# A macaron layer on one core: FFN experts unrolled with one ranking pass and a transposed compaction, and the first head group's rows loaded from GpSimd's queue

## The diff under test

FFN: the hardware loops of experts and of counting rounds are written out. The two ranking passes become one: strictly-greater and equal members are ranked side by side in a 512-wide tile, column sums are copied by ScalarE and added through two constant matrices, and a place is the rank of a greater member, or the sum of both for a tie, or out of range. Tiles are laid out expert by chunk, so that places and slot values are made for expert 0 alone first (`places(0, 1)`, `values_of(0)`) and for the others later. The compaction takes the slot values as the stationary operand and the one-hot as the moving one; one more matmul with a constant map turns its result into token number and gate. ScalarE prepares most of the values during the counting, normalises seven of eight blocks, and casts the upper part of the gathered rows. Indices have four buffers instead of two.

Attention: the loads of the first head group are issued by GpSimd with their own semaphore; the tail of the QKV part has another order on SP, ScalarE and VectorE.

```diff
 # one ranking pass (TensorE)
-                pe.matmul(turn[1][:, 0:NC * E], ones[:, :], gt..., start=True, stop=True)
-                ranks(rank, eq, s["eq_ranked"])          # 32 matmuls
-                pe.wait_ge(s["sel_ready"], START + 1)
-                ranks(rank, sel, s["sel_ranked"])        # 32 matmuls
+                for n in range(4):
+                    if n == 2:
+                        pe.wait_ge(s["masks_ready"], START + 2)
+                    m = pe.matmul(totalp[:, n * P:(n + 1) * P], members[:, n * P:(n + 1) * P], ones[:, :],
+                                  start=True, stop=True)
+                m.then_inc(s["totals_ready"], 1)
+                pe.matmul(rank[:, :], before[:, :], members[:, :], start=True, stop=False)
+                pe.wait_ge(s["totals_copied"], START + 1)
+                for n in range(4):
+                    m = pe.matmul(rank[:, n * P:(n + 1) * P], totals[:, n, :], earlier[:, :], start=False,
+                                  stop=False)
+                    if n >= 2:
+                        m = pe.matmul(rank[:, n * P:(n + 1) * P], totals[:, n - 2, :], mates[:, :], start=False,
+                                      stop=(n == 3))
 # compaction (TensorE)
-                        m = pe.matmul(slots[:, 0:SC * NV], hot[:, r, c, :],
-                                      mv[:, bass.ds(c * E + e, 1), :, :].rearrange("p o a v -> p (o a v)"),
+                        m = pe.matmul(slots[0:SC * NV, P:2 * P], mv[:, e, c, :, :].rearrange("p a v -> p (a v)"),
+                                      hot[:, e % 2, c, :], start=(c == 0), stop=(c == NC - 1))
+                def slot_values(e):
+                    pe.matmul(slots[:, 0:2 * SC], flat[:, :], slot_map[:, :], start=True, stop=True
+                              ).then_inc(s["slots_ready"], 1)
 # VectorE
+                def values_of(e):
+                    v, hi = vals[:, e, :, :], hi_f[:, e, :].unsqueeze(2).to_broadcast([P, NC, NV])
+                    for a in range(SC):
+                        m = dve.scalar_tensor_tensor(mv[:, e, :, a, :], hi, float(a), v, ALU.is_equal, ALU.mult)
+                dve.wait_ge(s["ranked"], START + 1)
+                places(0, 1)
+                values_of(0)
+                one_hot(0, 0)
+                one_hot(0, 1)
+                copy_slots(0)
+                slot_numbers(0)
+                places(1, E)
+                values_of(1)
+                one_hot(1, 0)
+                one_hot(1, 1)
+                copy_slots(1)
+                slot_numbers(1)
+                split_w1(0)
+                values_of(2)
+                split_gathered(0)
+                split_w2(0)
 # ScalarE
+                    for blk in (2 * part, 2 * part + 1):
+                        if blk == DVE_BLOCK:
+                            continue
+                        for c in range(blk * CPB, (blk + 1) * CPB):
+                            act.activation(xn[:, c, :], X[:, c, :], ACT.Identity, ...)
+                def gathered_upper(e):
+                    for k in range(KC):
+                        act.copy(xg_upper[:, k, :], turn[k][:, :]).then_inc(s["xT_hi"], 1)
 # attention, GpSimd
+                k_ones(pool, 0, first_rows)
+                for r in range(2):
+                    pool.wait_ge(stored[r], START + 2 * 16 * QB // 2)
+                    pool.wait_ge(m_stored[r], START + 16 * QB // 2)
+                load_group(pool, 0, first_rows)
 # attention, SP
-                for i in range(NB):
+                for i in range(NB - 1):
                     ...
                     store(i)
                     if i > 0:
                         store_m(i - 1)
-                    if i == QB + 1:
-                        k_ones(0)
-                        ...
-                        load_group(0)
+                store_m(NB - 2)
                 store_m(NB - 1)
+                store(NB - 1)
 # attention, ScalarE
                 shifts(NB - 2)
                 square(NB - 1)
+                shifts(NB - 1)
                 upper(NB - 1)
-                shifts(NB - 1)
 # attention, VectorE
-                for i in range(NB + 1):
+                for i in range(NB):
                     ...
+                    if i > 1:
+                        maxima(i - 2)
+                    multiply(i)
                     ...
+                maxima(NB - 2)
                 maxima(NB - 1)
                 ...                                       # the bound, up to wide_ready
+                rests(NB - 1)
 # attention, TensorE
-                pe.wait_ge(s["shifts_final"], START + 1)
+                    pe.wait_ge(s["shifts_final"], START + 1)   # only where the bound is exceeded
+                    if n == 0:
+                        pe.wait_ge(first_rows, 16 * (ROW_LOADS + ONES_LOADS))
```

More of the change, by code:

```diff
@@ L162 @@
 _at = 0
-for _name, _n in (("ident", P), ("same", P), ("before", P), ("iota", P), ("chunk", NC), ("row", 1),
-                  ("digits", 3 * (DIGITS + 1)), ("marks", 3 * DIGITS), ("causal", P), ("heads", 32)):
+for _name, _n in (("ident", P), ("same", P), ("chunk", NC), ("row", 1), ("digits", 3 * (DIGITS + 1)),
+                  ("marks", 3 * DIGITS), ("slot_map", 2 * SC),
+                  ("before", P), ("iota", P), ("causal", P), ("earlier", P), ("mates", P), ("heads", 32)):
     COLS[_name] = (_at, _at + _n)
@@ L167, with slot_map @@
 NCONST = _at
+NKEPT = COLS["before"][0]
+def slot_map():
+    m = np.zeros((P, 2 * SC), np.float32)
+    for a in range(SC):
+        m[a * NV:(a + 1) * NV, a] = (P, 1.0, 0.0, 0.0, 0.0)
+        m[a * NV:(a + 1) * NV, SC + a] = (0.0, 0.0, 0.5, 0.5, 0.5)
+    return m
 def constants():
@@ L188, in constants @@
     put("heads", p[:, None] % H == np.arange(32)[None])
+    mate = p[:, None] // NC == p[None] // NC
+    put("earlier", mate & (p[:, None] < p[None]))
+    put("mates", mate)
+    put("slot_map", slot_map())
     put("causal", np.where(p[None] > p[:, None], -1e30, 0.0))
@@ L250, in ffn @@
     nc = core.nc
-    ident, same, before, ones, iota, digit_marks, digits_i = (
-        const[k] for k in ("ident", "same", "before", "ones", "iota", "digit_marks", "digits_i"))
-    x_loaded = [core.sem("x_loaded", "sp") for _ in range(PARTS)]
+    ident, same, before, ones, iota, digit_marks, digits_i, earlier, mates, slot_map = (
+        const[k] for k in ("ident", "same", "before", "ones", "iota", "digit_marks", "digits_i", "earlier", "mates",
+                           "slot_map"))
+    NIDX = 4
+    x_loaded = [core.sem("x_loaded", "sp") for _ in range(NB)]
     wp_loaded = core.sem("wproj_loaded", "sp")
@@ L292, in ffn @@
         spread = sb("spread", [P, P])
[L293 to L302, removed]
+        thr = sb("thr", [P, E])
+        per = sb("probs_by_expert", [P, E, NC])
+        rem = sb("rem", [P, E, NC])
+        vals = sb("vals", [P, E, NC, NV], BF16)
+        member = sb("members", [P, 2, E, NC], BF16)
+        below = sb("below", [P, E, NC], BF16)
+        totals = sb("totals", [P, 4, P], BF16)
+        kept, place = sb("kept_ranks", [P, 2, E, NC]), sb("place", [P, E, NC])
+        pos_i, hi_i, lo_i = (sb(n, [P, E, NC], I32) for n in ("pos_i", "hi_i", "lo_i"))
+        hi_f, lo_f = sb("hi_f", [P, E, NC]), sb("lo_f", [P, E, NC], BF16)
+        mv = sb("mv", [P, E, NC, SC, NV], BF16)
+        hot = core.over("hot", xT, [P, 2, NC, P], BF16)
+        flat = sb("flat_slots", [P, P])
         room = sb("weights", [P, NC, C])
@@ L332, in ffn @@
         lgTp, lgp = ps[2:4], ps[6:8]
-        rank, slots = ps[3], ps[2]
+        rank, totalp, slots = ps[3], ps[4], ps[2]
         hps, ops = ps[3:6], ps[6:8]
-        def spread_values(eng, a):
-            return eng.tensor_tensor(mv[:, :, a, :], vals[:, :, :],
-                                     hot_hi[:, a, :].unsqueeze(2).to_broadcast([P, NC * E, NV]), ALU.mult)
+        BIG = float(2 * N)
+        DVE_BLOCK = NB - 2
+        act_blocks = [b for b in range(NB) if b != DVE_BLOCK]
         with nc.Block() as block:
@@ L346, in _ @@
                 sp.wait_ge(s["ws_padded"], START + 1)
-                sp.dma_start(ws[:, :, 0:E], w["ws"].rearrange("(k p) e -> p k e", p=P)).then_inc(ws_loaded, 16)
[L348 to L352, removed]
+                if x_dram is not None:
+                    for blk in range(NB):
+                        sp.dma_start(X[:, blk * CPB:(blk + 1) * CPB, :],
+                                     x_dram[blk * BLK:(blk + 1) * BLK, :].rearrange("(c p) d -> p c d", p=P)
+                                     ).then_inc(x_loaded[blk], 16)
+                sp.dma_start(ws[:, :, 0:E], w["ws"].rearrange("(k p) e -> p k e", p=P)).then_inc(ws_loaded, 16)
                 def load_y(blk):
@@ L393, in _ @@
                 for e in range(2):
[L394 to L403, removed]
+                    load_w1(e)
+                    load_w2(e)
+                for e in range(2, E):
+                    sp.wait_ge(s["h_ready"], START + FC * (e - 1))
```

(205 more changed lines are left out.)

333 lines of the change are left out of this document (147 added, 186 removed).

## The computation

```python
x = x + 0.5 * ffn(layernorm(x))        # x: 2 x 2048 x 256
x = x + attention(layernorm(x))        # 16 heads of 16, causal, rotary positions
x = x + 0.5 * ffn(layernorm(x))

def ffn(x):                            # N = 4096 tokens, E = 8 experts, k = N / E = 512
    route_prob = softmax(xf @ Ws + bs).T
    route_vals, routes = top_k(route_prob, k)          # each expert picks its 512 tokens
    xin = xf[routes]
    h = gelu(einsum('ekd,edf->ekf', xin, W1) + b1)     # f = 1024
    out = (einsum('ekf,efd->ekd', h, W2) + b2) * route_vals
    return zeros.at[routes].add(out)
```

## The kernel as it stood

| | |
|---|---|
| time, median of 3 runs (lowest to highest) | 1437.27 us (1435.55 to 1439.28) |
| profiled execution: its own time, its span | 1439.22 us, 1437.3 us |
| TensorE matmul busy (PE) | 1149.3 us, 80% of the span |
| ScalarE (ACT), VectorE (DVE), GpSimd (POOL) busy | 861.2, 769.0, 360.5 us |
| instructions | 21824 |

### One profiled run, no edit

One profiled execution on the slowest core, in us unless ns is written; L12 is line 12 of the kernel. 1 busy time (PEld: TensorE's weight loads), 2 busy tenths in 40 slices (PEclk: granted clock), 3 DMA queues, 4 the chain that ended last, 5 costly groups with the idle time before them and its releaser, 6 DMA issues. The chain is left out here.

```text
span 1437.3 us, 21824 instructions
## 1 busy us (share of the span) xinstructions
PE 1149.3 (80%) x7692; PEld 688.4 (48%) x7692; DVE 769.0 (54%) x1448; ACT 861.2 (60%) x1142; POOL 360.5 (25%) x409
## 2 busy tenths in 40 slices
PE   3323999996559829999999999999958333999996
PEld 2222898895325413333333333333326222898895
DVE  6577777772578812343331313332228577777772
ACT  3301644542249729999999999999933301544542
POOL 0004366453100001212121212212100004466453
PEclk9655999998779958999999999999979655999998
DMA  7801444432626789070734437170034701444432
GB/s 234 276 0 30 110 107 120 109 85 26 194 73 222 183 191 184 8 97 14 95 44 62 64 41 90 19 98 11 9 108 139 263 1 29 110 107 120 108 85 27
DMA packets 87669, 139.99 MB, mean 97 GB/s; under 512 B 9088, under 2 KB 63232, under 8 KB 84224
## 3 DMA queue, kind: packets, MB, share of 16 engines
q1 hardware_dynamic: 75296, 122.09, 35.3%
q0 software_dynamic: 12288, 16.79, 6.6%
HBM read 92.38 MB, written 46.40 MB: 97 GB/s over the span
## 5 line engine op out<-in xcount | busy, mean ns | idle before, releaser
L1284 ACT ACTIVATE probs<-psum 128x1024 f32<-128x1024 f32 (+3 forms) x640 | 509.5, 994 | 19.2 <-PE psum L1386 16.8
L1401 PE MATMUL psum<-probs,v_ones 128*32 128x512 f32 (+3 forms) x2560 | 303.6, 547 | 0.6 <-ACT probs L1284 0.6
L1386 PE MATMUL psum<-q_rows,k_rows 49*128 49x512 f32 (+3 forms) x1280 | 252.3, 450 | 16.7 <-ACT probs L1284 10.6
L1386 PEld LDWEIGHTS psum<-q_rows,k_rows 49*128 49x128 f32 x1280 | 115.6, 186 | 288.6 <-ACT probs L1284 267.3
L1194 POOL TENSOR_SCALAR_AFFINE_SELECT probs<-probs 128x256 f32<-128x256 f32 x256 | 103.3, 410 | 570.2 <-ACT probs L1284 566.6
L1515 DVE LOAD_MASK_SELECT den<-psum x32 | 0.4, 14 | 368.9 <-PE psum L1401 368.9
L488 ACT ACTIVATE hT<-psum,b1T 128x512 f32<-128x512 f32 x128 | 87.7, 689 | 137.4 <-PE psum L636 137.2
L634 PE MATMUL psum<-weights_upper,hT_upper 128*128 128x256 f32 x512 | 152.9, 299 | 0.6
L635 PE MATMUL psum<-weights_rest,hT_upper 128*128 128x256 f32 x512 | 151.6, 296 | 0.0
L636 PE MATMUL psum<-weights_upper,hT_rest 128*128 128x256 f32 x512 | 151.5, 296 | 0.0
L419 POOL DMA_INDIRECT xg<-xn_dram,idx x64 | 95.7, 1496 | 165.9 <-DVE idx L811 134.1
(11 more groups left out here) (184 smaller groups left out, 1578.7 us busy)
## 6 DMA issues: line engine op xcount, KB each, us to landing
weights<-in_L_ffn_W_dram SPq DMA_DIRECT2D x32, 1024.0 KB, 6.7
qk_dram<-qk_parts SPq DMA_DIRECT2D x16, 1024.0 KB, 7.4
q_rows<-qk_dram SPq DMA_DIRECT2D x48, 256.0 KB
k_rows<-qk_dram SPq DMA_DIRECT2D x48, 256.0 KB
xn_dram<-weights SPq DMA_DIRECT2D x8, 1024.0 KB, 4.5
X<-in_L_attn_x_dram SPq DMA_DIRECT2D x4, 1024.0 KB, 9.6
x_dram<-X SPq DMA_DIRECT2D x1, 4096.0 KB
X<-x_dram SPq DMA_DIRECT2D x8, 512.0 KB, 8.7
```

The source lines that it names most:

```text
L1284: act.activation(pr_[:, n % RING_P, :, c0:BLK], src[:, n % RING_S, :, c0:BLK], ACT.Exp, scale=SCALE).then_inc(s["expd"], 1)
L1386: m = pe.matmul(ps[2 * (n % RING_S) + tl][:, c0:BLK], kr[rows, g % 2, pr, kt * P:(kt + 1) * P], qr[rows, g % 2, pr, q * BLK + c0:(q + 1) * ...
L1401: m = pe.matmul(ps[6 + blk % 2][32 * j:32 * j + 32, c0:BLK], va[:, b * TC + kt, (h0 + j) * VW:(h0 + j) * VW + 32], pr_[:, (n + j // 2) % R ...
```

## On the chip

New time over old: 0.9585, so faster.

| | before | after |
|---|---|---|
| time, median (lowest to highest) | 1437.43 us (1435.55 to 1439.28) | 1377.07 us (1374.07 to 1379.21) |
| ratio to before, 95% interval | | 0.9585 (0.957 to 0.960) |
| profiled execution: its own time, its span | 1439.22 us, 1437.3 us | 1374.07 us, 1372.4 us |
| PE, DVE, ACT, POOL busy | 1149.3, 769.0, 861.2, 360.5 us | 1128.8, 722.7, 892.1, 368.3 us |
| instructions | 21824 | 20248 |

The account below looks back on a forecast made before the run. The prediction held that chains of dependent steps set the time where the change acts, with no engine full. Its sum was 1437.27 - 32 (FFN fronts) - 15 (QKV shifts) = 1390 us, range 1374 to 1409.

Parts of the forecast that it names:

- the front of the two FFNs: Threshold to first expert matmul: only expert 0's share stands before its one-hot; matmul 16 us earlier, twice that 32 us.
- The expert loop: Inside the FFNs' expert loop TensorE hardly waits (2.7 us once); swapped compaction and moved casts change it by about nothing.
- the swapped compaction: In the expert loop, swapping the compaction's operands was claimed to change the time by about nothing.
- The tail of QKV: End of QKV: loads on GpSimd's queue and big store last bring the shifts near 507 us, 15 us gained.
- the right wait: End of QKV: ScalarE waits 15.95 us, until 522.45 us, for the shift store behind row loads in SP's queue.
- 11.30 us: End of QKV: claimed distance of the shift store behind the row loads in SP's queue.
- The norm: Norm, mostly on ScalarE after the change: put at nothing, slower per quarter but begun earlier.
- 32 and 15: Forecast gains: 32 us from the two FFN fronts, 15 us from the shifts at the end of QKV.

## Review

### Why the prediction was right, and where it was not

**The cause.** The main cause of the 60.4 us is the front of the two FFNs: from the threshold to the first expert's matmul 27.80 and 28.17 us instead of 43.89 and 44.49, 32.4 us together. The prediction said that this stretch is one chain, that only expert 0's share need stand ahead of its indices, and that the first matmul would come 16 us earlier in each FFN. All of that held: the indices came at 104.59 us (104.5 forecast), the matmul at 119.90 (120). Moving the places and values of the other experts back ahead of expert 0's one-hot, and nothing else, delayed the first matmul by 8.27 and 8.65 us and cost 16.35 us in all (1393.42 us). That is half of what the fronts gained. Most of the rest is the single ranking pass: in the first FFN the ranks are read at 95.10 us instead of 102.02, with the values no longer prepared by VectorE in between. That was read from the two traces and not run alone.

**The expert loop, a step that failed.** The prediction let the loop change "by about nothing", because TensorE hardly waited in it (2.7 us once). It shrank by 8.3 and 8.8 us. A TensorE that never waits can still be slow, in two ways that the waits do not show. First, the 32 matmuls of a compaction took 2.39 us in the loop, and 0.81 us when written out with the same operands. Second, behind 11 of the 12 compactions in the loops the granted clock fell to the 1.2 GHz level: in one of them it reads 0.53 over the next 3.36 us, where 16 matmuls ran instead of about 30. Both came from one thing: the loop addressed each expert's values through a register. With constant addresses for the values, and for the places of VectorE's one-hot, in the same hardware loop (experts 2 to 7 then work on the rows of experts 0 and 1, the same amount of work) the compaction took 0.80 us, the clock stayed at 1.00, an expert took 24.18 us instead of 27.27, and the two expert stretches shrank by 18.4 and 18.6 us. VectorE's one-hot was no faster (2.28 us a half either way), so the address that cost time is TensorE's.

**What the swapped compaction took back.** The net gain in the expert stretches hides a loss. With the values as the stationary operand the one-hot's 128 columns move instead of 20 columns of values: 1.88 us for a compaction instead of 0.81, and one matmul more for the token numbers (0.29 us). With the one-hot as the stationary operand again, VectorE making the token numbers, and the rest of the change kept, an expert took 24.2 us instead of 25.71, the front of each FFN was 1.5 to 1.7 us shorter, and the kernel took 1354.93 us, 22.1 us less than with the whole change. The prediction had put this too at nothing. The Trainium skill, in "TensorE: Matmul & The Clock Gate", section "Wait — 56ns, not 53.3ns?", has matmuls of N moving columns start N ÷ 2.4 GHz plus about 2.5 ns apart at the full clock, and never less than about 25 ns. The runs agree: 0.81 us by 32 is 25 ns at 20 columns, and 1.40 us by 32 is 44 ns at 100. At 128 columns the starts in the trace are 56 ns apart, the 56 ns of that page; the 1.88 us hold 0.09 us more, between the compaction and the next matmul.

**The tail of QKV, mis-sized.** The prediction named the right wait, ScalarE's for the store of the shifts, and expected that moving the row loads to GpSimd's queue would end it: 15 us. Counted from the last down product, the last shifts came 7.4 us earlier (167.8 us behind it instead of 175.3) and the first scores 10.7 us. The other 3.2 us lie between the bound and the first scores, 1.18 us instead of 4.40: TensorE no longer waits there for a signal from SP, which the prediction did not price and no run took alone. With the attention part alone put back the kernel lost 8.2 us.

What failed here is the cause that the prediction gave for the wait: it was not the place behind the row loads in SP's queue alone that held the store. The prediction read 11.30 us as the store's distance behind the row loads; in the trace it is how long SP's queue was issuing the store. Before, the store that ScalarE waited for was issued at 496.46 us and waited for until 522.45, 26.0 us. After, with the loads on another queue, an earlier block's store was issued at 458.81 us and waited for until 485.38, 26.6 us. The loads still fill the transfer engines (their share between 457 and 485 us reads 1.03, that is full), and between 458 and 467 us SP's queue moved no packet at all. With four buffers for the shifts instead of two, so that nobody waits for that store, the first scores came another 10.3 us earlier and the kernel took 1367.8 us; then a store of q and k held ScalarE's last cast for 5.29 us, and the first exponential came only 6.8 us earlier. The Trainium skill, in "DMA: Bandwidth & Descriptors", section "Issuing engines are not separate DMA queues", states that transfers started by ScalarE, SyncE or GpSimd run on the same 16 DMA engines and interleave. By that rule a new queue changes the order but not the load, and the trace agrees: between 467 and 482 us GpSimd's queue took 54% of the engines' time and SP's 47%.

**The norm.** ScalarE normalises seven of eight blocks, which the prediction put at nothing. The threshold came at 92.10 us instead of 92.16 in the first FFN, and 1.5 us sooner after attention in the second. The counting rounds, now written out, lie in the same stretch, and no run separates the two.

**The sum.** Forecast: 32 and 15, 47 us. Read from the traces: 32.4 for the fronts, 17.1 for the expert stretches, 10.7 for the tail, 1.6 up to the thresholds, and 3.2 inside attention proper, 64.9 in all between the two profiled executions and 60.4 between the medians. The 3.2 us are not the attention part's, for with the attention of before put back attention proper took 521.15 us, as after. They fall in its first 21 us: the 21st of its 640 exponentials starts 21.1 us after the first scores before and 17.9 us after, and from there on the two traces keep step. In that time the granted clock read 0.50 for 17.2 us before and for 7.5 us after, then 1.00. That this is the cause was not run alone. The 1377.07 us lie inside the range of 1374 to 1409 because what the loop gained beyond the forecast outweighed what the tail fell short of it.

### What to carry to other kernels

An engine without waits is not an engine at its best: compare the time of the same small instructions inside and outside a loop, and look at the granted clock right behind them, before calling a loop's cost nothing. When two ideas travel in one change, time each alone; here one of them gave 22 us back. And a transfer that lands late behind heavy traffic is not freed by giving the traffic another queue; a spare buffer takes the wait away.

### What the runs showed of the hardware that had not been expected

Small matmuls whose moving operand had its address in a register started about 70 ns apart (68 to 74 in the twelve compactions of the loops; 2.39 us for the 32 shown), against 25 ns (0.80 us for 32) with a constant address in the same hardware loop. Behind 11 of these 12 groups of sparse matmuls the granted clock fell to the 1.2 GHz level (0.53 over the next 3.36 us in one of them), although the records show TensorE busy for 2.34 of the 2.39 us ahead of the fall; behind one group it stayed at 1.00. Behind the same matmuls 25 ns apart it stayed at 1.00 each time.
